# First attention, VectorE: NF4 levels between maximum and normalisation, and each half of the batches normalised on its own exponentials

**Profile.** How to read it: one execution, slowest core, us unless ns; L and a number is a source line. 1 busy time by engine, 2 the same in 40 slices (tenths; PEclk the granted TensorE clock), 3 DMA queues, 4 the chain that set the end, 5 groups by cost and what they waited for, 6 DMA issues and landing times. The chain is left out here.

```text
span 1557.7 us, 24646 instructions
## 1 busy us (share of the span) xinstructions
PE 1454.6 (93%) x7373; PEld 1212.8 (78%) x7374; DVE 1135.4 (73%) x1835; ACT 858.2 (55%) x2000; POOL 429.2 (28%) x408
## 2 busy tenths in 40 slices
PE   4779999999999999999999998999978999789998
PEld 3657887887888888888878887888766788578877
DVE  7587898889788887888987146685554888777733
ACT  5277477476676666674764342564324888233221
POOL 4323332333343143143333110000005555043300
PEclk8999999999999999999999999999999999989999
DMA  5411210310302212112112003110004442054201
GB/s 172 162 52 48 89 50 31 103 45 20 114 34 66 68 54 69 52 47 88 44 37 74 1 28 127 55 41 1 1 1 108 100 104 76 1 166 124 65 14 41
DMA packets 66138, 100.17 MB, mean 64 GB/s; under 512 B 8679, under 2 KB 33928, under 8 KB 65928
## 3 DMA queue, kind: packets, MB, share of 16 engines
q1 hardware_dynamic: 58300, 84.26, 17.3%
q0 software_dynamic: 2240, 7.34, 1.8%
q10 hardware_dynamic: 5548, 7.94, 1.4%
HBM read 84.62 MB, written 12.80 MB: 63 GB/s over the span
## 5 line engine op out<-in xcount | busy, mean ns | idle before, releaser
L199 DVE SCALAR_TENSOR_TENSOR ncode<-nsign,ncode 128x512 f32<-128x512 bf16 (+1 forms) x462 | 366.1, 793 | 61.2 <-ACT nsign L736 28.2
L736 ACT ACTIVATE nsign<-nnorm 128x512 bf16<-128x512 f32 x420 | 247.5, 626 | 51.6 <-DVE ncode L199 46.5
L668 POOL CAST qk_hi<-raw_qk 128x512 fp32r<-128x512 f32 x62 | 44.9, 724 | 369.3 <-PE pj L941 355.5
L744 ACT ACTIVATE prob<-prob,nmax 128x128 f32<-128x128 f32 x256 | 99.2, 389 | 50.2 <-DVE nmax L856 50.2
L939 PE MATMUL pj<-v_hi,cT_hi 128*128 128x512 f32 x264 | 104.3, 395 | 7.0 <-ACT V L701 7.0
L939 PE MATMUL pj<-cT_hi,qk_hi 128*128 128x512 f32 x256 | 105.9, 414 | 0.3 <-ACT V L701 0.2
L940 PE MATMUL pj<-v_lo,cT_hi 128*128 128x512 f32 x264 | 103.4, 392 | 0.0
L939 PE MATMUL pj<-xT_hi,qk_hi 128*128 128x512 f32 x256 | 101.3, 396 | 0.5 <-ACT V L701 0.5
L941 PE MATMUL pj<-cT_hi,qk_lo 128*128 128x512 f32 x256 | 101.8, 398 | 0.0
L940 PE MATMUL pj<-cT_lo,qk_hi 128*128 128x512 f32 x256 | 101.8, 397 | 0.0
L941 PE MATMUL pj<-v_hi,cT_lo 128*128 128x512 f32 x256 | 100.1, 391 | 0.0
(11 more groups left out here) (250 smaller groups left out, 3778.9 us busy)
## 6 DMA issues: line engine op xcount, KB each, us to landing
raw_qk<-in_wqk SPq DMA_DIRECT2D x31, 512.0 KB, 4.4
raw_o<-in_wo SPq DMA_DIRECT2D x32, 256.0 KB, 2.7
nraw<-in_nf_src POOLq DMA_DIRECT2D x28, 256.0 KB, 4.1
raw_v<-in_wv SPq DMA_DIRECT2D x28, 256.0 KB, 4.5
nf_dq<-nraw ACTq DMA_DIRECT2D x28, 256.0 KB, 2.8
raw<-nf_dq SPq DMA_DIRECT2D x22, 256.0 KB, 2.9
raw_first<-in_gq SPq DMA_DIRECT2D x18, 256.0 KB, 2.8
k1d_hi<-k_dram SPq DMA_DIRECT2D x32, 128.0 KB, 2.6
```

Source lines behind the costliest of these rows:

```text
L199: return dve.scalar_tensor_tensor(code, sign, float(NF4_CODE[k + 1]), code, op0=ALU.min, op1=ALU.max)
L668: pool.tensor_copy(dst, src).then_inc(s_whi, 1)
L736: act.activation(nsign[:, k % 4, :], nnorm[:, c % 2, :], ACT.Sign, bias=-nf4_threshold(lev)).then_inc(s_nsign, 1)
L744: e = act.activation(prob[:, h % 2, tile(b)], prob[:, h % 2, tile(b)], ACT.Exp, bias=nmax[:, h % 2, b:b + 1], accum_out=rsum[:, h % 2, b:b ...
```

**Starting point.**

- median of 3 runs: 1556.19 us (1554.77 to 1556.57)
- profiled execution, its own time: 1559.65 us
- its span: 1557.7 us
- TensorE busy: 1454.6 us (93%)
- VectorE busy: 1135.4 us (73%)
- ScalarE busy: 858.2 us (55%)
- mean granted TensorE clock: 0.977
- 540 to 660 us (120 us): TensorE, VectorE, ScalarE busy: 117.64, 99.95, 81.09 us

**Task.**

```python
score = jnp.einsum('bqhd,bkhd->bhqk', h_q, h_k) + position_bias[None]
score = jnp.where(m, score, -jnp.inf)
score = jnp.where(m, jax.nn.softmax(score, axis=-1), 0.0)
attn = jnp.einsum('bhqk,bkhd->bqhd', score, h_v).reshape(b, lq, H * DH)
...
absmax = jnp.max(jnp.abs(flat), axis=1, keepdims=True)       # NF4, flat: blocks of 64 weights
normalized = flat / jnp.where(absmax == 0, 1.0, absmax)
idx = jnp.searchsorted(bounds, normalized)                   # 15 bounds
dq = NF4_CODE[idx] * absmax
```

**Patch.** The sums are inverted, multiplied by the row flag and applied for each half of 4 batches, each half after its own exponentials. For heads 1 and 2 the two levels that stood ahead of the maxima stand between maxima and normalisation; for head 3, two levels ahead of the maxima become one behind them. The level that is left over is folded at the end of the group, where the list folds what remains. The order of ScalarE's and TensorE's lists stays.

```diff
@@ def _(dve):
-                         (s_alo, 2 * GH), (s_nprep, 4 * GH), (s_nlev, N_NF), (s_ndq, GH), (s_rsum, 2 * GH)):
+                         (s_alo, 2 * GH), (s_nprep, 4 * GH), (s_nlev, N_NF), (s_ndq, GH), (s_rsum, 4 * GH)):
...
                 def normalize(h):
-                    sums = rsum[:, h % 2, :]
-                    dve.wait_ge(s_exp, nth(2 * GH, g, 2 * h + 1))
-                    dve.reciprocal(sums, sums).then_inc(s_rsum, 1)
-                    dve.wait_ge(s_rsum, nth(2 * GH, g, 2 * h))
-                    dve.tensor_tensor(sums, sums, M.rowany[:, :], ALU.mult).then_inc(s_rsum, 1)
-                    dve.wait_ge(s_rsum, nth(2 * GH, g, 2 * h + 1))
                     for j in range(2):
+                        cols = slice(QUAD * j, QUAD * (j + 1))
+                        sums = rsum[:, h % 2, cols]
+                        dve.wait_ge(s_exp, nth(2 * GH, g, 2 * h + j))
+                        dve.reciprocal(sums, sums).then_inc(s_rsum, 1)
+                        dve.wait_ge(s_rsum, nth(4 * GH, g, 4 * h + 2 * j))
+                        dve.tensor_tensor(sums, sums, M.rowany[:, cols], ALU.mult).then_inc(s_rsum, 1)
+                        dve.wait_ge(s_rsum, nth(4 * GH, g, 4 * h + 2 * j + 1))
                         part = prob[:, h % 2, half(j)].rearrange("p (b k) -> p b k", b=QUAD)
-                        scale = rsum[:, h % 2, QUAD * j:QUAD * (j + 1)].unsqueeze(2).broadcast_to([P, QUAD, S])
+                        scale = rsum[:, h % 2, cols].unsqueeze(2).broadcast_to([P, QUAD, S])
                         dve.tensor_tensor(part, part, scale, ALU.mult).then_inc(s_prob, 1)
...
                 for h in (1, 2, 3):
                     if h > 1:
                         bias_and_max(h - 1)
+                        nf4_levels(2)
                         normalize(h - 1)
                     nf4_levels(6 if h == 2 else 5)
                     attn_low(h - 1)
-                    nf4_levels(2)
                 bias_and_max(3)
+                nf4_levels(1)
```

**Outcome.** Slower: a run takes 1.5% more time than it did.

The changed kernel takes 1580.67 us (median; 1579.35 to 1582.04) against 1556.38 us: a ratio of 1.0151, with a 95% interval of 1.0133 to 1.017. It is slower by 24.3 us. The profiled execution spans 1578.4 us, 20.7 us more than before.

A forecast was written before the change was run, and what follows sets the result against it. TensorE was taken to bound the stage, with 18.4 us of waits for normalised probabilities to win back. 3.5 us from head 1 and 2 us from head 2 gave 1556.2 - 5.5 = 1550.7, forecast as 1551 us, range 1547 to 1556.5.

The forecast's parts named there:

- TensorE bounds the stage and its wait for normalised probabilities, 18.4 us, is what can be given back: Whole stage: only TensorE's 18.4 us wait, mostly from head 1 of the looped groups, can shrink; everything else touched is off the path.
- The maxima of head 1 start 1.4 us earlier: Head 1 of the looped groups, VectorE: with two levels moved from ahead of them, the maxima start 1.4 us earlier.
- The exponentials start 1.2 us later, because of the sign: Head 1, ScalarE: its last sign waits for a level now behind both maxima, so exponentials start at 564.7, some 1.2 us later.
- The split wins it back, about 0.5 us a group: Head 1: first half normalised during the second's exponentials; second half ready about 0.5 us earlier in seven groups, 3.5 us.
- Head 2's wait of 0.42 us goes, in perhaps five groups, 2 us: Head 2, without such a sign: maxima and exponentials come earlier, TensorE's 0.42 us wait goes in perhaps five groups, 2 us.
- The doubled small operations lie where VectorE is idle: VectorE, each head: the doubled small operations, 0.4 us a head, fall in idle time.
- The rival: Head 1: ScalarE's copies come 1.2 us later, TensorE waits for transposed probabilities, 1557.5 us; no chance of its own given.

**Why the prediction was wrong.**

The prediction was 1551 us, faster by 5 us, with 1547 to 1556.5 as its range. The kernel took 1580.67 us, slower by 24.3 us, ratio 1.0151.

**The main cause: where the levels stand.** The first of the two levels moved behind the maxima of head 1 is one that ScalarE's last sign ahead of the exponentials waits for. So the exponentials wait for maxima, level and sign, and TensorE for the exponentials: the sign waited 3.9 us or more in each of the seven looped groups. With the levels moved alone, and no code loaded in the loop, the kernel took 1575.1 us, 17.2 us more than the kernel before beside it. With that one sign put behind the exponentials as well it took 1563.0 us. So 12.1 us of the 17.2 are that sign, shown by moving it. In the whole change, its code moved so that none is loaded in the loop, the same edit took back less, 6.4 us (1575.4 to 1569.0): with the exponentials early, VectorE was still in the two moved levels when those of the first half had ended, and TensorE waited 3.05 us all the same. What the moved levels cost beyond the sign was not taken apart by a run; the table below shows what it goes with, 3.5 us more of waits and 13.7 us more at 1.2 GHz than in the kernel before.

**The second cause: the loop's code.** The split by halves makes VectorE's loop longer (1899 instructions of VectorE instead of 1835 in all, eight a group), and that made the chip load the loop's code again at every jump: 30 more packets on the instruction queue, and six gaps of 2.7 to 3.1 us. With the code moved by 94 increments of an unused semaphore ahead of the loop, gaps and packets vanished and the changed kernel took 1575.4 us; those increments cost 2.4 us at the start, so the loading is worth 7.7 us by its own two medians, 9.3 us against the kernel before timed beside each. The kernel before, moved by 40 such increments, lost 13.1 us with no other edit.

Without the loading and the increments' 2.4 us, the whole change costs 15.0 us, 2.2 less than the levels moved alone. That is all that the split won back, and it is near the noise of these medians.

Head 1 of the seven looped groups, from the traces (means over the groups, or sums where it says so; the last row between 100 and 900 us):

| | before | the change | levels moved alone | levels moved, sign later |
|---|---|---|---|---|
| maxima start after the scores, us | 5.7 | 6.1 | 5.4 | 5.3 |
| exponentials start after the scores, us | 7.1 | 10.7 | 9.6 | 6.8 |
| TensorE's waits for probabilities, sum, us | 14.9 | 29.7 | 27.1 | 18.4 |
| time at 1.2 GHz, sum, us | 13.6 | 23.9 | 41.0 | 27.3 |

Point by point:

- "TensorE bounds the stage and its wait for normalised probabilities, 18.4 us, is what can be given back." The right wait, but it was also what could grow: to 30.5 us.
- "The maxima of head 1 start 1.4 us earlier." This step failed. In the group that the prediction was worked out on they started 6.18 us after TensorE's scores of that head in the change and 5.37 us with the levels moved alone, 4.97 us before. Over the seven groups they came 0.3 us earlier with the levels moved alone and 0.4 us later in the change. VectorE's operations ahead of them were stretched: four levels took 5.50 us instead of 4.38. Every stretched level lay beside an operation of GpSimd; what sets how many do was not isolated. Adding and taking away durations did not tell when VectorE arrives.
- "The exponentials start 1.2 us later, because of the sign." The mechanism was right, the size was not (the prediction's own terms make 564.75, which is 1.4 us): 2.9 us later with the levels moved alone (9.33 instead of 6.41 us after the scores), 4.5 us in the change (10.90 us); over the seven groups 2.4 and 3.6 us. Of the 3.3 us by which 4.5 differs from 1.2, 2.6 are the start of the maxima, and the rest is mostly the level that the sign waited for, 1.5 us instead of the 0.7 in the sum. This is the step that the forecast of a gain turned on.
- "The split wins it back, about 0.5 us a group." From the last exponential on it does what was said: the second half was ready 1.2 us after it, where it had taken about 3.1 us. But alone, with the increments' 3.0 us taken off, it moved the time by less than 1 us. In the change it had to win against a delay two to four times the one in the sum.
- "Head 2's wait of 0.42 us goes, in perhaps five groups, 2 us." It went in all seven, and more with it: from its scores to the weighing of the values head 2 took 13.6 us instead of 14.4, 5.6 us in all. This term was too small, and could not save the sum: at head 1 the same way took 20.0 instead of 17.0 us on average, 20.4 us more in all.
- "The doubled small operations lie where VectorE is idle." With the split alone the time did not tell otherwise. What was missed is that they are also code.
- Missing in the sum was TensorE's clock. With the levels moved alone TensorE ran 4.5 us at 0.50 of its clock, 1.2 GHz, after a wait of 3.6 us. But the kernel before paid too: where it had waited 0.92 and 1.02 us the clock stayed at 1.00 in three groups and had a mean of 0.71 over 5 us in the fourth, and it fell after its three waits of about 2.4 us. Where the clock had stayed at 1.00 before and fell in the change, the waits grew by 2.45 us (3.50 and 0.89 instead of 0.92 and 1.02), and the stretch behind the first of them, the second wait included, took 6.36 instead of 4.94 us.
- The rival, that later exponentials make TensorE wait for the transposed probabilities (1557.5 us; its terms make 1557.7), was right that the later exponentials could turn the gain into a loss. Its own mechanism was not seen: with the levels moved alone TensorE waited 1.9 us in all for transposed probabilities, as before. The 3.4 us by which that wait grew in the change (1.9 to 5.3 us) came with the loading of code, at head 0, and went with it.

On the clock, the section "Part 1: The HAM clock gate" of the page "TensorE: Matmul & The Clock Gate" in the Trainium skill says that TensorE falls to 1.2 GHz when it idles and returns to 2.4 GHz after sustained work; by that rule the 0.50 after a wait of 3.6 us and the return to 1.00 behind it agree. The length of one wait did not settle it: in the kernel before with its code moved by 40 increments, the clock stayed at 1.00 after a wait of 3.15 us. On the loading of code, the section "Instruction fetch mechanics" of "Runtime: NRT & Kernel Launch" in the Trainium skill says that a taken branch whose target is no longer in the window of held pages forces a fetch before execution goes on; the gaps marked issue and the packets on q14, which came and went with the place of the code, agree.

**What to carry to other kernels.**

When two engines pass buffers in turn, moving work on one moves waits in the other's list: write both lists side by side, and look for an entry ahead of the critical one that waits for what was moved. Here one sign held back eight exponentials, and moving it back was worth 12 us with the levels moved alone and 6 us in the whole change. When an edit lengthens a loop, even by small instructions in idle time, compare the packets of the instruction queue and the waits marked issue at the jump; here they told whether its code was being loaded anew. Look at every pass of a loop before taking one as the pattern: four of the seven groups of the kernel before were alike, and three were not. And price a TensorE wait that grows from 1 to over 3 us above its own length, since the clock can fall behind it: at head 1 it fell after every wait of 3.5 us or more, though not after one of 3.15 us.

**What the runs showed of the hardware.**

- Whether a loop is loaded again depends on its length and on where it lies: the unchanged loop of VectorE ran for more than 430 us without one packet of code, and took five packets of 8 KB a pass when its code lay 40 instructions further on. The longer loop did the opposite when moved by 94.
- The gap at the jump was 2.92 us behind an operation that itself had to wait, 0.95 us behind 2.4 us of work; that queued work covers the loading is a reading of these two. Yet the smaller gaps cost more time (13.1 us against 7.7 to 9.3): the delay grew from 1.1 us at head 0 to 1.8 us at head 1. What sets by how much is open.
- In the changed kernel VectorE's levels of 128x512 took 0.68 to 0.70 us whenever GpSimd did nothing and up to 1.76 us beside its operations; the additions of the bias, which read the scores from where TensorE put them, stayed at 0.68 to 0.69 us beside the same operations.
- An increment of a semaphore as an instruction of its own is not free: 94 of them in a row took VectorE 10.1 us, 0.11 us each.
